# Spilled queries and keys laid out by lane and read back in 6 transfers a sequence, earlier partial waits at the start, and 16-row expert-share matmuls padded to 128 rows

### Which function is being tuned?

```python
h = patches(x) @ W + b + pos_emb               # 16 image tokens a sequence, 768 -> 256
h = concat([h, txt], axis=1)                   # 16 + 128 = 144 tokens, 256 features
h = h + attn1(layernorm(h))                    # 16 heads of 16, qkv and fc, residual inside
h = h + ffn(layernorm(h))

def ffn(x):
    x = x + attn2(rmsnorm(x, w_ln1))           # 16 heads of 64, latent keys, rope, causal
    xn = rmsnorm(x, w_ln2)
    return x + shared_expert(xn) + sum_e comb[n, e] * expert_e(xn)   # top 2 of 8, silu-gated, 256 -> 128 -> 256
```

### What was edited?

The 768 features of the embedding are loaded and multiplied in thirds; ScalarE issues the loads of the patches, SyncE those of the weights. The query and key weights have a semaphore of their own, and TensorE, VectorE and ScalarE wait for the other weights only where they use them. Three tables of 144 KB are loaded later, after GpSimd has added the tiles of the second sequence. The weight columns are permuted on the host so that the four heads of a lane lie in adjacent rows of the spill; the first part is spilled twice, and each of the six slots is then read with one transfer of 16 lanes x 2 rows of 4,608 bytes (before: rows of 1,152 bytes). Each of the three stack tiles has its own semaphore. The tables of the expert shares get 128 partitions, of which all but 16 hold zeros, so `spread_share` multiplies over 128 rows; GpSimd clears them once.

```diff
     pos = sb("e_pos", [P, DT, IMG_TOK])
-    HALF = KT_EMB // 2
-
-    def load(sp):
-
-        for i in range(2):
-            half = slice(i * HALF, (i + 1) * HALF)
-            sp.dma_start(weights[:, half], dram["tok_w"][:, half]).then_inc(sem[f"weights{i}"], 16)
-            sp.dma_start(patches[:, half], dram["patches"][:, half]).then_inc(sem[f"weights{i}"], 16)
-        sp.dma_start(bias[:], dram["tok_b"]).then_inc(sem["small"], 16)
-        sp.dma_start(pos[:], dram["pos"]).then_inc(sem["small"], 16)
+    LOADS = 3
+    EACH = KT_EMB // LOADS
+
+    def load_weights(sp):
+
+        for i in range(LOADS):
+            some = slice(i * EACH, (i + 1) * EACH)
+            sp.dma_start(weights[:, some], dram["tok_w"][:, some]).then_inc(sem[f"weights{i}"], 16)
+
+    def load_patches(act):
+
+        for i in range(LOADS):
+            some = slice(i * EACH, (i + 1) * EACH)
+            act.dma_start(patches[:, some], dram["patches"][:, some]).then_inc(sem[f"weights{i}"], 16)
+
+    def load_small(act):
+
+        act.dma_start(bias[:], dram["tok_b"]).then_inc(sem["small"], 16)
+        act.dma_start(pos[:], dram["pos"]).then_inc(sem["small"], 16)
...
         for k in range(KT_EMB):
-            if k % HALF == 0:
-                pe.wait_ge(sem[f"weights{k // HALF}"], 32)
+            if k % EACH == 0:
+                pe.wait_ge(sem[f"weights{k // EACH}"], 32)
             for t in range(DT):
...
-        dve.wait_ge(sem["small"], 32)
+        dve.wait_ge(sem["small"], 16 * (2 + DT))
         dve.wait_ge(sem["product"], 1)
...
     keys_rem = sb("a_keys_rem", [P, HPG, GROUPS, Q], BF16)
-    spill = [nc.dram_tensor(f"a_spill{i}", [PARTS, P, GROUPS * T], BF16).ap() for i in range(2)]
+    spill = [nc.dram_tensor(f"a_spill{i}", [PARTS + 1, P, GROUPS * T], BF16).ap() for i in range(2)]
...
-        at = ((h % HPG * 2 + which) * GROUPS + h // HPG) * T
+        at = ((which * HPG + h % HPG) * GROUPS + h // HPG) * T
         return stacks[s % STAGES][:, at + a:at + b]
...
-        return stacks[s % STAGES][:].rearrange("r (j w g c) -> r j w g c", j=HPG, w=2, g=GROUPS)
+        return stacks[s % STAGES][:].rearrange("r (w j g c) -> r j w g c", j=HPG, w=2, g=GROUPS)
...
-    STACKS = 10
+    STACKS, AGAIN = SPLIT, PARTS
...
         for d in range(DT):
-            sp.dma_start(h[:, d, own, IMG_TOK:], dram["txt"][:, d, own]).then_inc(sem[f"text{i}"], 16)
+            sp.dma_start(h[:, d, own, IMG_TOK:], dram["txt"][:, d, own]).then_inc(embed_sem["small"] if i == 0 else sem["text1"], 16)
...
-        for dst, name in ((wqk, "wqk"), (bqk, "bqk"), (wv, "wv"), (bv, "bv"), (half, "half"), (fcw, "fcw"), (fcb, "fcb")):
+        for dst, name in ((wv, "wv"), (bv, "bv"), (half, "half"), (fcw, "fcw"), (fcb, "fcb")):
             sp.dma_start(dst[:], dram[name]).then_inc(sem["weights"], 16)
+    def load_qk_weights(sp):
+
+        for dst, name in ((wqk, "wqk"), (bqk, "bqk")):
+            sp.dma_start(dst[:], dram[name]).then_inc(sem["w_qk"], 16)
+
     def load_tables(pool):
-        own = slice(SPLIT * HD1, P)
         for dst, src in ((ident[:], dram["ident"]), (quadrant[:], dram["quadrant"]), (place[:], dram["place"]),
-                         (keys_rem[own], dram["owner_rem"]), *((blocks(i)[own, :, 1], dram["owner"]) for i in range(STAGES))):
+                         (keys_rem[SPLIT * HD1:], dram["owner_rem"])):
             pool.dma_start(dst, src).then_inc(sem["tables"], 16)
+    def load_owner(pool, i):
+
+        pool.dma_start(blocks(i)[SPLIT * HD1:, :, 1], dram["owner"]).then_inc(sem["owner"], 16)
+
+    def stack_done(engine, s):
+
+        engine.wait_ge(sem[f"stack{s % STAGES}"], 16 * STACKS * (s // STAGES + 1))
+
     def stack(sp, n):
-        row, plane, src = GROUPS * T, P * GROUPS * T, spill[n % 2]
-
-        def write(part, made):
-
-            if part == 0:
-
-                need_all(sp, (sem[made], 2 * n + 2), (sem["stack"], 16 * STACKS * (n - 1)))
-            else:
-                sp.wait_ge(sem[made], 2 * n + 2)
-            sp.dma_start(src[part], parts[part][:].rearrange("p a b j -> p (a b j)")).then_inc(sem[f"spill{part}"], 16)
-
-        def read(slot, a, b):
-
-            dst = stacks[n % STAGES][slot * HD1:(slot + 1) * HD1, :].rearrange("d (j w c) -> d j w c", w=2, j=HPG)
-            if a == b:
-                sp.dma_start(dst.rearrange("d j w c -> d (j w) c"),
-                             bass.AP(tensor=src.tensor, offset=src.offset + a * plane,
-                                     ap=[[row, HD1], [HD1 * row, 2 * HPG], [1, row]])).then_inc(sem["stack"], 16)
-            else:
-                for w, part in enumerate((a, b)):
-                    sp.dma_start(dst[:, :, w, :],
-                                 bass.AP(tensor=src.tensor, offset=src.offset + part * plane + w * HD1 * row,
-                                         ap=[[row, HD1], [Q * row, HPG], [1, row]])).then_inc(sem["stack"], 16)
-
-
-        write(0, "c1")
-        write(1, "c2")
-
-
-        need_all(sp, (sem["spill0"], 16 * (n + 1)), (sem["st"], GROUPS * (n + 1 - STAGES)))
+        row, plane, src = HEADS * T, 2 * HD1 * HEADS * T, spill[n % 2]
+
+        def write(part, at):
+
+            sp.dma_start(src[at], parts[part][:].rearrange("p a b j -> p (a b j)")).then_inc(sem[f"spill{part}"], 16)
+
+        def read(slot, q_at, k_at):
+
+            dst = stacks[n % STAGES][slot * HD1:(slot + 1) * HD1, :].rearrange("d (w c) -> d w c", w=2)
+            sp.dma_start(dst, bass.AP(tensor=src.tensor, offset=src.offset + q_at * plane,
+                                      ap=[[row, HD1], [HD1 * row + (k_at - q_at) * plane, 2], [1, row]])
+                         ).then_inc(sem[f"stack{n % STAGES}"], 16)
+
+        sp.wait_ge(sem["c1"], 2 * n + 2)
+        if n >= 2:
+            stack_done(sp, n - 2)
+        write(0, 0)
+        write(0, AGAIN)
+        sp.wait_ge(sem["c2"], 2 * n + 2)
+        write(1, 1)
+
+
+        need_all(sp, (sem["spill0"], 32 * (n + 1)), (sem["st"], GROUPS * (n + 1 - STAGES)))
         read(0, 0, 0)
-        write(2, "c3")
+        sp.wait_ge(sem["c3"], 2 * n + 2)
+        write(2, 2)
         sp.wait_ge(sem["spill1"], 16 * (n + 1))
         read(1, 0, 1)
-        read(2, 1, 0)
+        read(2, 1, AGAIN)
         read(3, 1, 1)
...
         read(4, 0, 2)
-        read(5, 2, 0)
+        read(5, 2, AGAIN)
...
         if g == 0:
-            pe.wait_ge(sem["stack"], 16 * STACKS * (s + 1))
+            stack_done(pe, s)
             need(pe, sem["exp"], GROUPS * s)
...
         pe.wait_ge(sem["rows"], GROUPS * s + g + 1)
+        if s == 0 and g == 0:
+            pe.wait_ge(sem["owner"], 16 * STAGES)
         if g == 0:
...
         act.wait_ge(sem["qk"], 2 * n + which + 1)
-        need(act, sem["spill0"], 16 * n)
+        need(act, sem["spill0"], 32 * n)
         act.activation(parts[0][:, which], qk[:, which], ACT.Copy).then_inc(sem["c1"], 1)
...
         if n == 0:
-            pool.wait_ge(sem["text0"], 16 * DT)
             pool.wait_ge(embed_sem["embedded"], 1)
...
-    WEIGHTS, TABLES, CONST = 16 * 7, 16 * (4 + STAGES), 2
+    W_QK, WEIGHTS, TABLES, CONST = 16 * 2, 16 * 5, 16 * 4, 2
     stage = Parts()
+    stage.load_qk_weights, stage.load_owner, stage.W_QK, stage.STAGES = load_qk_weights, load_owner, W_QK, STAGES
     stage.load_text, stage.load_weights, stage.load_tables, stage.stack, stage.mean = (
...
     w_ln = sb("m_w_ln", [P, DT])
-    expert_rows = sb("m_expert_rows", [2 * EXPERTS, EXPERTS, P], F32R)
+    expert_rows = sb("m_expert_rows", [P, EXPERTS, P], F32R)
...
     comb_parts = sb("m_comb_parts", [P, TILES, 2, EXPERTS], F32R)
-    comb_rows = [sb(f"m_comb_rows{i}", [2 * EXPERTS, CHUNK], F32R) for i in range(2)]
+    comb_rows = [sb(f"m_comb_rows{i}", [P, CHUNK], F32R) for i in range(2)]
...
-        pool.dma_start(expert_rows[:], dram["expert_rows"]).then_inc(sem["tables"], 16)
+        for tile in (expert_rows, *comb_rows):
+            last = pool.memset(tile[:].bitcast(F32), 0.0)
+        last.then_inc(sem["zero"], 1)
+        pool.wait_ge(sem["zero"], 1)
+        pool.dma_start(expert_rows[0:2 * EXPERTS], dram["expert_rows"]).then_inc(sem["tables"], 16)
...
+        act.wait_ge(sem["zero"], 1)
         act.wait_ge(sem["combT"], n + 1)
         need(act, sem["share"], EXPERTS * (n - 1))
-        act.activation(comb_rows[q][:], misc[0:2 * EXPERTS, 0:width], ACT.Copy).then_inc(sem["rows"], 1)
+        act.activation(comb_rows[q][0:2 * EXPERTS], misc[0:2 * EXPERTS, 0:width], ACT.Copy).then_inc(sem["rows"], 1)
...
     b = a["L0_attn_qkv_b"].reshape(HEADS, 3, HD1)
-    f["wqk"] = feature_tiles(w[:, :, 0:2].reshape(D, 2 * D)).reshape(P, DT, GROUPS, P)
-    f["bqk"] = column(b[:, 0:2].ravel())
+    by_lane = w[:, :, 0:2].reshape(D, GROUPS, HPG, 2, HD1).transpose(0, 1, 3, 4, 2)
+    f["wqk"] = feature_tiles(by_lane.reshape(D, 2 * D)).reshape(P, DT, GROUPS, P)
+    f["bqk"] = column(b[:, 0:2].reshape(GROUPS, HPG, 2, HD1).transpose(0, 2, 3, 1).ravel())
```

(14 more changed lines are left out.)

### What did one profiled run look like?

How to read it: one execution, slowest core, us unless ns; L and a number is a source line. 1 busy time by engine, 2 the same in 40 slices (tenths; PEclk the granted TensorE clock), 3 DMA queues, 4 the chain that set the end, 5 groups by cost and what they waited for, 6 DMA issues and landing times.

```text
span 453.0 us, 10014 instructions; the slowest of 8 cores (441.5 to 453.0 us)
## 1 busy us (share of the span) xinstructions
PE 396.9 (88%) x3808; PEld 316.6 (70%) x3808; DVE 247.1 (55%) x687; ACT 226.7 (50%) x513; POOL 158.6 (35%) x182
## 2 busy tenths in 40 slices
PE   4195599999989859899999999999799999999997
PEld 3083365666667525878778777878578888898886
DVE  5143557887777592737557474836363443544323
ACT  1033446755664524666667685766735453343221
POOL 3136324544333330515252432324342533343221
PEclk9677879999989865999999999999999999999999
DMA  7938761364344102033523334131200000000101
GB/s 166 236 121 195 141 119 51 85 119 84 73 82 102 32 22 58 21 89 105 141 73 111 80 98 99 56 93 41 67 1 1 2 0 1 35 1 0 37 0 36
DMA packets 26495, 32.56 MB, mean 72 GB/s; under 512 B 6268, under 2 KB 19740, under 8 KB 26448
## 3 DMA queue, kind: packets, MB, share of 16 engines
q1 hardware_dynamic: 25296, 31.07, 28.4%
q0 software_dynamic: 1152, 0.85, 1.3%
HBM read 18.54 MB, written 4.72 MB: 51 GB/s over the span
## 4 chain that ended last, share of the span: by engine, by line
PE 48%; DVE 18%; issue 11%; ACT 10%; DMA 6%; POOL 5%; SPq 2%; DVEq 0%; POOLq 0%; ACTq 0%
PE psum L1369 11%; PE psum L1394 6%; PE psum L937 3%; PE psum L386 3%; DMA a_spill<-a_part 3%; DVE a_nmax L446 3%; PE psum L388 3%; DMA h<-in_txt 2%; PE psum L401 2%; POOL b_roped_lo L1161 2%; PE psum L827 2%; ACT b_stack_b L1100 2%; PE psum L1379 2%; PE psum L372 2%; DVE m_up L1412 1%
## 5 line engine op out<-in xcount | busy, mean ns | idle before, releaser
L1369 PE MATMUL psum<-m_xn,m_up 128*128 128x384 f32 x324 | 61.6, 339 | 0.0
L1369 PEld LDWEIGHTS psum<-m_xn,m_up 128*128 128x128 f32 x324 | 56.2, 188 | 1.1 <-issue 0.8
L1564 POOL TENSOR_TENSOR m_hidden<-m_hidden,m_hidden 128x384 fp32r<-128x384 f32 x26 | 26.4, 1015 | 65.2 <-ACT m_hidden L1543 65.2
L1543 ACT ACTIVATE m_hidden<-m_hidden 128x384 fp32r<-128x384 f32 x26 | 13.7, 526 | 53.1 <-PE psum L1394 42.1
L1477 DVE TENSOR_TENSOR m_gated<-psum,m_silu 128x384 f32<-128x384 f32 x23 | 12.8, 558 | 44.3 <-PE psum L1369 28.6
L1155 POOL TENSOR_TENSOR b_with_cos<-b_raw,b_rope_cos 128x720 f32<-128x720 f32 x8 | 13.7, 1713 | 63.0 <-ACT b_raw L1082 63.0
L1394 PE MATMUL psum<-m_hidden,m_down 128*128 128x384 f32 x156 | 33.6, 352 | 0.0
L1394 PEld LDWEIGHTS psum<-m_hidden,m_down 128*128 128x128 f32 x156 | 26.0, 188 | 4.2 <-issue 4.0
L446 DVE TENSOR_REDUCE a_nmax<-psum 128x4 f32<-128x576 f32 x32 | 24.0, 752 | 6.5 <-PE psum L343 6.2
L545 ACT ACTIVATE a_prob<-psum 128x576 f32<-128x576 f32 x32 | 20.9, 652 | 11.3 <-PE psum L376 10.9
L1172 POOL TENSOR_TENSOR b_ot<-b_ouz,b_rz 128x576 f32<-128x576 f32 x8 | 14.8, 1844 | 24.4 <-ACT b_rz L1133 24.4
(11 more groups left out here) (247 smaller groups left out, 1027.4 us busy)
## 6 DMA issues: line engine op xcount, KB each, us to landing
a_stacks<-a_spill SPq DMA_DIRECT2D x64, 72.0 KB, 3.5
b_stacks<-b_nope SPq DMA_DIRECT2D x64, 72.0 KB, 2.1
a_spill<-a_part SPq DMA_DIRECT2D x24, 144.0 KB, 2.9
a_stacks<-a_spill SPq DMA_DIRECT2D x16, 144.0 KB, 3.5
b_stacks<-b_roped_hi SPq DMA_DIRECT2D x32, 72.0 KB, 2.1
b_stacks<-b_roped_lo SPq DMA_DIRECT2D x32, 72.0 KB, 2.1
m_raw_up<-in_up SPq DMA_DIRECT2D x4, 512.0 KB, 3.9
m_raw_down<-in_down SPq DMA_DIRECT2D x4, 256.0 KB, 4.0
```

The lines of the kernel that those rows point to most:

```text
L1369: mm = pe.matmul(gu[b][w][:, 0:width], up_parts[a][:, i, k, w, :], xn_parts[p][x][:, k, :], start=(j == 0 and k == 0), stop=(j == 2 and k ...
L1564: pool.tensor_tensor(hidden_parts[b][1][:], hidden[b][:], hidden_parts[b][0][:].bitcast(F32), ALU.subtract).then_inc(sem["lo"], 1)
```

### How long did it take before?

| | |
|---|---|
| measured runs | median 453.53 us (451.66 to 454.42) |
| profiled execution | 454.89 us; span of its slowest core 453.0 us |
| TensorE busy | 396.9 us, 88% of the span (VectorE 55%, ScalarE 50%, GpSimd 35%) |
| 0 to 60 us | TensorE busy 32.5 us, granted clock 0.77 and 0.76, 16 DMA engines busy 0.74 and 0.68 |
| 60 to 150 us (first attention) | TensorE busy 83.1 of 90 us, clock 0.94 to 0.95 |
| 360 to 453 us (experts) | TensorE busy 89.3 of 93 us, clock 0.99 |
| reads of the stacks | 64 of 72 KB and 16 of 144 KB, each 3.5 us from issue to landing (the page's median) |
| issues of SyncE for the first sequence's stack | 0.43 us each in the chain |

### Did it help?

Run time went down by 3.0%.

| | before | after |
|---|---|---|
| measured | median 452.6 us (451.31 to 454.42) | median 439.78 us (437.69 to 440.16) |
| ratio | 1 | 0.9704, 95% interval 0.9669 to 0.974 |
| profiled execution; its slowest core | 454.89 us; 453.0 us | 437.69 us; 435.9 us |

What follows compares the result with a forecast made beforehand. A chain from the start sets the end, and TensorE limits the experts. Terms 5 + 4 + 2 + 4 (start, first stack, loop, experts), taken as about 14 us, gave 439.5 us, range 432 to 447 us.

Steps and rivals of the forecast that it cites:

- the experts: Expert stage, TensorE the limit: share matmul on 128 rows instead of 16 saves 24 times 0.18 us, about 4 us.
- the start: Kernel start: with the finer wait the first mean begins near 13.5 us, not 18.46; about 5 us gained.
- the first stack: Spill and stack reads of the first sequence: fewer issues and longer rows; 4 us in the sum.
- the loop: Loop over sequences: a stack read of 3.16 us is still in the chain; longer rows lighten it, 2 us gained.
- the 1.3 us that the prediction gave to the issues: First sequence: four fewer reads, one more write save three SyncE issues of 0.43 us, about 1.3 us.
- The way to be slower: Reads onto 16 partitions land 2.5 us later in 8 sequences, 20 us, ending near 460 us; slower by over 1%: 0.05.

### Why the time came out as forecast, though most of its terms did not

The forecast took 14 us off 453.5 us, to 439.5 us; the kernel went from 452.6 to 439.78 us, 12.8 us less. In the traces 7.2 us of the gain lie in the experts and 6.0 us ahead of them. The terms of the forecast were 5 us for the start, 4 us for the first stack, 2 us for the loop and 4 us for the experts, which make 15 and not the 14 that were used. Three of the four were off, the experts too small, the stack and the loop too large, and the total is right because these errors cancelled. That is luck.

**Main cause, the experts: 4 us forecast, 7.2 us measured.** The mechanism was right. TensorE sets the pace there, and the share product on 16 rows stood between products on 128 rows at a cost. With 16 rows put back alone the kernel took 447.85 us in place of 439.78; its expert stage went from 95.7 back to 102.5 us from the first to the last gate product, and what follows from 7.1 back to 7.5 us, the figures of the kernel before. The term that was mis-sized is the price of one such product: the prediction read 0.37 us to the next product, subtracted 0.19 us for a normal one, and stopped there. The period of a whole expert shows more: 3.69 us with few rows and 3.30 us with 128, so 0.39 us and not 0.18. The rest lies on both sides of that gap: the stretch of twelve full products ahead of the share product is 0.09 us longer with 16 rows (2.17 and 2.08 us), and that of the six behind it 0.10 us (1.15 and 1.05). So the 0.19 us read as normal held a part of the cost; a full product among full ones takes 0.17 us (2.08 us for twelve).

Of 24 times 0.39 us, 9.4 us, the kernel keeps 7.2. About 2 us go at the two places where one chunk of tokens follows another: there the step from one gate group to the next became longer, from 4.93 to 5.59 us and from 4.55 to 5.21 us. TensorE now waits there for VectorE, as its timeline of the kernel after shows (352 to 366 us):

```profile
361.48 0.42 PE L1400 MATMUL psum<-m_comb_rows,m_expert_rows 128*128 128x384 f32 x1 [0.55 <-DVE m_hidden L1501]
...
363.53 0.83 PE L1374 MATMUL psum<-ident_f,m_comb_parts 128*16 128x128 f32 x6 [0.60 <-DVE m_comb_parts L1487]
```

In the whole stage these two waits grew from 0.3 to 1.9 us. With 64 rows in place of 128 the stage took 103.1 us, so it does not matter whether half of the rows or most of them are missing.

The Trainium skill, "TensorEngine Tiling (Array Packing)", section "Key Properties", says that changing the tiling mode, not just the tile, drains TensorE. The traces fit that: 16 and 64 rows cost the same, and the weight loads stand idle both ahead of the partial product and behind it (6.0 and 4.0 us in all before, 1.3 us and nothing after). They do not show the mode itself.

**The start: 5 us forecast, 5.7 us measured at the first mean, 6.0 us where the experts begin.** The step held: the first mean was held by weights that it does not use, and it now starts at 12.7 us in place of 18.4, right behind its sums (12.6 us). With the old waits put back alone it started at 15.4 us and the kernel took 442.5 us. With the old waits and the three tables back at the front it started at 18.6 us and the kernel took 443.8 us. So with the old waits the order of the loads is worth 3.2 us at the mean, and with the new order the finer wait is worth 2.7. In the run with both put back the sums were ready at 12.7 us and the query and key weights and their bias had landed by 15.9 us (medians of the cores), ahead of the 17.3 us at which the query product starts now. By these numbers the finer wait alone is enough for the whole 5.7 us, but it was not run with the tables first. The two together are worth 4.0 us at the end by the medians, 5.6 us by the ratios (0.9828 against 0.9704).

That the moved tables sped up the weights is a matter of shared transfers: GpSimd issued the tables and SyncE the weights, and yet 432 KB less ahead of them let the last weight land 3.2 us earlier. The Trainium skill, "DMA: Bandwidth & Descriptors", section "Queues, rings and completion order", says that SyncE and ScalarE each own one ring on each of the same 16 DMA engines, and not engines of their own. In these runs the other issuer is GpSimd, and its transfers hold those of SyncE by the 3.2 us.

**The first stack: 4 us forecast, nothing measured at the first scores and about 1 us at the second sequence.** The step that failed is that three issues fewer at 0.43 us, and longer rows, shorten the way from the spill to the scores. With the old ten reads put back alone the kernel took 439.77 us, not the 446 us that 4 us here and 2 us in the loop would make. Where the rest of the start ran at the old pace, the new stacks took 12.2 us from the first spill to the first scores and the old ones 12.0. SyncE was done with the issues of a stack sooner, 2.7 us from the second read on in place of 5.0, but the last read then landed 5.5 us after its issue in place of 4.2. From the landing of the first read to that of the last it took 6.3 us after and 6.5 us before: 864 KB both times, in 6 reads and in 10, so neither the number of issues nor the length of the rows sets this time.

The saved issues show one step later, since the spill of the second sequence stands behind them in SyncE's order. From the first scores to those of the second sequence the two kernels with ten reads took 19.7 and 19.8 us, and the six kernels with six reads 18.3 to 19.1 (medians of each core's stretch); ScalarE waited there 3.2 and 3.6 us for that spill, and 2.3 to 2.9 with six reads. So the gain of 4.5 us at the first scores is 5.5 us at those of the second sequence. This 1 us is near the 1.3 us that the prediction gave to the issues. Whether it reaches the end is not shown, as the times of the two layouts, 439.77 and 439.78 us, differ by less than their runs do.

Besides, the earlier start ran into transfers that had not ended. The spill is issued at 22.6 us in place of 28.5, 5.8 us earlier, but the first scores come only 4.5 us earlier: from the spill to the first read are 2.9 us after, 1.8 before. In the runs with 16 and with 64 rows, which start as the change does, these are 4.3 and 5.0 us, so this loss differs among executions with the same start. With the tables moved behind the spill it was 2.3 us, but then the tables met the reads, the first scores came at 37.2 us in place of 35.9 and the kernel took 441.9 us. So part of what the start had won was given back to the transfers under way.

**The loop: 2 us forecast, under 1 us measured.** From the first scores to the second attention are 80.0 us, with the old stacks 80.5, before the change 80.9 (medians of each core's stretch). The step that failed is the reading of one line: a stack read of 3.16 us at 107.49 us stood in the chain of waits and was priced as waiting. VectorE's timeline of the kernel before, 104 to 113 us, shows that nothing waited for it:

```profile
109.79 0.36 DVE L487 SCALAR_TENSOR_TENSOR a_ou<-psum,a_half,a_ou 128x144 f32<-128x144 f32 x1
110.06 0.44 DVE L409 TENSOR_TENSOR a_xc<-h,psum 128x288 f32<-128x288 f32 x1
110.44 0.01 DVE L494 LOAD_MASK_SELECT a_z<-a_den  x1
110.44 0.30 DVE L494 STREAM_SHUFFLE a_z<-a_den 128x144 f32<-128x144 f32 x1
110.45 0.06 DVE L493 MEMSET waited<- 1x1 f32 x1
110.66 0.67 DVE L440 COPY a_keys_rem<-a_stacks 96x256 bf16<-96x256 bf16 x1
```

The copy that reads the stack begins as the work ahead of it ends, with no idle time noted. The chain went back to the transfer because it ended last, while the engine was busy up to the same moment. The view of waits, from 60 to 120 us, has no line with a transfer as the releaser, and that would have priced this wait at zero.

**The way to be slower**, reads that land 2.5 us later in each of 8 sequences, did not occur: the reads did land 0.5 us later after their issue (4.0 us in place of 3.5, the medians of the two profiles), and from 60 to 165 us no engine waited for one.

### What carries over to other kernels?

In a stage where TensorE sets the pace, look for products on fewer than 128 rows among full ones and price them by the period of the whole group, not by the gap behind the product: here 24 of them cost 7.2 us, and rows of zeros removed it. A transfer in the chain of waits is worth its length only if an engine's own line shows idle time for it. And where transfers fill the start, a finer wait moves work into a stretch in which the same loads are still under way, so it has to be priced to the next point that needs a transfer.

### What did the runs show of the hardware?

A weight load on 16 or 64 rows lasts as long as one on 128 rows (182 to 188 ns), but among full products there are 10.2 us of idle time ahead of 24 such loads and ahead of the full loads behind them, about 0.4 us for each pair; with 128 rows 1.3 us remain. Rows of 16 and of 64 make no difference: 3.69 us for an expert with either, 3.30 us with 128.

The time to issue a transfer is not constant: SyncE needs 0.3 to 0.43 us for most, but the write of the third part took 2.11 us in one run, and five reads took 2.30, 3.56 and 6.00 us in three runs that differ in what else was under way. That many bytes in flight lengthen an issue fits these three, but it was not tried by itself.

Reads of the same 864 KB onto 16 partitions each landed over 6.5 us as 10 transfers with rows of 1,152 bytes and over 6.3 us as 6 with rows of 4,608 bytes.
